# Token shift of an MLP input copied within SBUF, and its first group's stages moved behind the last attention window

## What was changed

The shifted half is copied from X to XS directly, by two DMAs: rows 1 to 127 from rows 0 to 126 of the same tile, and row 0 of tiles 1 to 3 from row 127 of tiles 0 to 2. Row 0 of tile 0 is set to zero once in each layer by VectorE (mzero), and mstat waits for it. The DRAM tensor and mout are gone. For group 0 of a layer, mstat moves from inside step 31 of the windows to the start of step 32, mnorm from place 6 to place 36 of step 32, and mtr from place 20 of step 32 to the start of step 33. The last window's wout and wres stand in their ordinary place in step 33, ahead of the first mup.

```diff
-        if n == 12:
-            out += [("mout", L, 0), ("mout", L, 1)]
+        if n == NU:
+            out += [("mstat", L, 0, 0), ("mstat", L, 0, 1)]
         if n == NU + 1:
-            out += [("mones", L)]
+            out += [("mtr", L, 0, 0), ("mtr", L, 0, 1), ("mones", L)]
...
-            if n == NU - 1 and place == 30:
-                out += [("mstat", L, 0, 0), ("mstat", L, 0, 1)]
-            if n == NU and place == 20:
-                out += [("mtr", L, 0, 0), ("mtr", L, 0, 1)]
-            if n == NU and place == 6:
+            if n == NU and place == 36:
                 out += [("mnorm", L, 0, 0), ("mnorm", L, 0, 1)]
-            if kind in ("wout", "wres") and u == NU - 1:
-                continue
...
 def mlp_first(L):
-    return [("mshift", L, 0), ("mshift", L, 1)]
+    return [("mzero", L), ("mshift", L, 0), ("mshift", L, 1)]
...
-            if (kind, part, b) == ("mup", (0,), 0):
-                out += [("wout", L, NU - 1), ("wres", L, NU - 1)]
...
+            def mzero(L):
+                dve.wait_ge(*filled("wval", L, NU - 1))
+                dve.memset(XS[0:1, :, 0, :], 0.0).then_inc(sem["xs_zero"], 1)
+
             def mstat(L, b, half):
...
                 if half == 0:
+                    if b == 0:
+                        dve.wait_ge(sem["xs_zero"], L + 1)
...
-            def mout(L, b):
+            def mshift(L, b):
                 s = b % 2
                 sp.wait_ge(*drained("wout", L, 4 * b + 3))
-                if L or b >= 2:
-                    sp.wait_ge(sem[f"xs_in{s}"], 32 * (4 * L + b // 2))
-                else:
-                    sp.wait_ge(sem["xd_zero"], 32)
-                sp.dma_start(t["xd"][s, 1:S + 1].rearrange("(i p) d -> p i d", p=P), X[:, b, :, P:D]).then_inc(sem[f"xs_in{s}"], 16)
-
-            def mshift(L, b):
-                s = b % 2
                 if b < 2:
                     sp.wait_ge(*filled("wval", L, NU - 1))
                 else:
                     sp.wait_ge(sem["hn"], 2 * (NB * L + b - 1))
-                sp.wait_ge(sem[f"xs_in{s}"], 32 * (4 * L + b // 2) + 16)
-                sp.dma_start(XS[:, s], t["xd"][s, 0:S].rearrange("(i p) d -> p i d", p=P)).then_inc(sem[f"xs_in{s}"], 16)
+                sp.dma_start(XS[1:P, s], X[0:P - 1, b, :, P:D]).then_inc(sem[f"xs_in{s}"], 16)
+                sp.dma_start(XS[0:1, s, 1:4], X[P - 1:P, b, 0:3, P:D]).then_inc(sem[f"xs_in{s}"], 16)
```

More of the change, by code:

```diff
@@ L230 @@
     (1, "mup", (1,), 0), (1, "mdown", (0,), 1), (1, "mnorm", (1,), -1), (1, "fstore", (1,), 2), (1, "yload", (), 0),
-    (2, "mup", (2,), 0), (2, "mdown", (1,), 1), (2, "mtr", (0,), -1), (2, "fstat", (0,), 1), (1, "mout", (), -3), (2, "mshift", (), -3),
+    (2, "mup", (2,), 0), (2, "mdown", (1,), 1), (2, "mtr", (0,), -1), (2, "fstat", (0,), 1), (2, "mshift", (), -3),
     (3, "mup", (3,), 0), (3, "mdown", (2,), 1), (3, "mtr", (1,), -1), (3, "frstd", (0,), 1),
@@ L238, in mlp_stages @@
 def mlp_stages(L, chores):
-    out = [("mout", L, 2), ("mshift", L, 2), ("mstat", L, 1, 0), ("mstat", L, 1, 1)]
+    out = [("mshift", L, 2), ("mstat", L, 1, 0), ("mstat", L, 1, 1)]
     for n in range(NB + 2):
@@ L347 @@
     ["sq", "sumsq", "sumsq_max", "rnorm", "roped", "qk_normed", "qkt_hi", "expd", "wpv", "q_pad", "recip", "p_scaled", "o_hi"] +
-    ["xd_zero", "xs_in0", "xs_in1", "mstats", "mmean", "mvar", "mrstd", "hn", "ht_hi", "ht_lo", "gate5", "u_hi", "u_lo", "y_in", "x_res",
+    ["xs_zero", "xs_in0", "xs_in1", "mstats", "mmean", "mvar", "mrstd", "hn", "ht_hi", "ht_lo", "gate5", "u_hi", "u_lo", "y_in", "x_res",
      "fstats", "fmean", "fvar", "frstd", "fnormed", "out"]
@@ L1225, in vector @@
             does = dict(begin=begin, split_w=split_w, tr_lo=tr_lo, mix=mix, mix_sum=mix_sum, heads_lo=heads_lo, amax=amax, fold=fold, inv=inv, res=res, stats=stats, norm_last=norm_last, rot=rotations, split_qkv=split_qkv, wzero=wzero,
-                        wtrl=wtrl, wrot=wrot, wsum=wsum, wadd=wadd, wqkl=wqkl, wmax=wmax, wrecip=wrecip, wol=wol, wres=wres, mstat=mstat,
+                        wtrl=wtrl, wrot=wrot, wsum=wsum, wadd=wadd, wqkl=wqkl, wmax=wmax, wrecip=wrecip, wol=wol, wres=wres, mzero=mzero, mstat=mstat,
                         mnorm=mnorm, mup=mup, split_mlp_lo=split_mlp_lo, mones=mones, mtail=mtail, mdown=mdown, fstat=fstat, fnorm=fnorm)
@@ L1575, in load_consts @@
                 sp.dma_start(mk[:], t["c_mask"]).then_inc(sem["mask_in"], 16)
-                for s in range(2):
-                    sp.dma_start(t["xd"][s, 0:1], t["c_mask"][0:1, 0:P]).then_inc(sem["xd_zero"], 16)
                 sp.dma_start(qks[:], t["f_qks"]).then_inc(sem["qks_in"], 16)
@@ L1615, in sync @@
                         load_qkv=load_qkv,
-                        load_mlp=load_mlp, load_consts=load_consts, load_rot=load_rot, mout=mout, mshift=mshift, yload=yload)
+                        load_mlp=load_mlp, load_consts=load_consts, load_rot=load_rot, mshift=mshift, yload=yload)
             for s in STAGES:
@@ L1713 @@
     t["rs"] = nc.dram_tensor("rs", (P, 64), F32, kind="Internal").ap()
-    t["xd"] = nc.dram_tensor("xd", (2, S + 1, P), F32, kind="Internal").ap()
     t["od"] = nc.dram_tensor("od", (2, 4 * P, S), F32, kind="Internal").ap()
```

## The computation

```python
def shift_token(t):
    t1, t2 = jnp.split(t, 2, axis=-1)
    t2 = jnp.pad(t2, ((0, 0), (1, 0), (0, 0)))[:, :-1]
    return jnp.concatenate([t1, t2], axis=-1)

def _layer(x, wqkv, qs, ksc, wo, lg, lb, w1, b1, w2, b2):
    ...
    x = x + o @ wo
    h = shift_token(x)
    mu = h.mean(-1, keepdims=True)
    var = h.var(-1, keepdims=True)
    h = (h - mu) / jnp.sqrt(var + 1e-05) * lg + lb
    h = h @ w1 + b1
    a, g = jnp.split(h, 2, axis=-1)
    h = a * jax.nn.gelu(g, approximate=False)
    x = x + h @ w2 + b2
    return x
```

## Where the time went without the edit

| | |
|---|---|
| median of 3 runs | 2251.81 us |
| lowest and highest | 2236.65 and 2252.33 us |
| the profiled execution's own time | 2236.65 us |
| its span in the profile | 2234.3 us |
| TensorE busy | 2109.7 us (94%) |
| VectorE busy | 1661.7 us (74%) |
| ScalarE busy | 1501.9 us (67%) |
| GpSimd busy | 1327.5 us (59%) |

### Its profile

How to read it: one execution, slowest core, us unless ns; L and a number is a source line. 1 busy time by engine, 2 the same in 40 slices (tenths; PEclk the granted TensorE clock), 3 DMA queues, 4 the chain that set the end, 5 groups by cost and what they waited for, 6 DMA issues and landing times.

```text
span 2234.3 us, 44819 instructions
## 1 busy us (share of the span) xinstructions
PE 2109.7 (94%) x13992; PEld 1475.9 (66%) x13992; DVE 1661.7 (74%) x3987; ACT 1501.9 (67%) x3418; POOL 1327.5 (59%) x1376
## 2 busy tenths in 40 slices
PE   3899999999999999977999999899989999998998
PEld 2544444444444444346888888788878888887887
DVE  4777888777888888747888888656388888886675
ACT  2287777777888888855777777554367777775443
POOL 0344555533334444477888877454378887875775
PEclk7699999999999999999999999999999999999999
DMA  7667677665756666434545455300055554552111
GB/s 154 109 125 147 140 146 137 144 143 124 154 136 155 159 160 137 140 101 105 131 109 115 103 115 110 93 26 6 1 138 116 111 113 107 108 114 62 58 62 43
DMA packets 201337, 248.92 MB, mean 111 GB/s; under 512 B 26584, under 2 KB 119512, under 8 KB 201112
## 3 DMA queue, kind: packets, MB, share of 16 engines
q1 hardware_dynamic: 198552, 237.68, 47.7%
q0 software_dynamic: 2560, 8.39, 1.1%
HBM read 97.47 MB, written 63.44 MB: 72 GB/s over the span
## 4 chain that ended last, share of the span: by engine, by line
PE 77%; DMA 5%; POOL 5%; SPq 4%; ACT 3%; DVE 3%; issue 2%; POOLq 0%; ACTq 0%; DVEq 0%
PE PS L485 14%; PE PS L487 12%; PE PS L486 12%; PE PS L606 9%; PE PS L590 8%; PE PS L573 5%; PE PS L699 5%; PE PS L675 5%; PE PS L684 4%; DMA KS<-hs 3%; PE PS L659 2%; SPq L1496 2%; SPq L1464 1%; ACT PT L827 1%; DMA hs<-HL 1%
## 5 line engine op out<-in xcount | busy, mean ns | idle before, releaser
L1003 DVE TENSOR_REDUCE MX<-PS 128x1 f32<-128x512 f32 x1024 | 642.5, 682 | 167.1 <-PE PS L573 156.9
L827 ACT ACTIVATE PT<-PS 128x512 f32<-128x512 f32 x1024 | 546.2, 599 | 129.5 <-PE PS L590 127.6
L573 PE MATMUL PS<-KS,QS 48*128 48x512 f32 x1024 | 357.0, 454 | 43.7 <-DMA KS<-hs 33.5
L590 PE MATMUL PS<-QS,KS 50*128 50x512 f32 x1024 | 385.5, 456 | 6.4 <-ACT PT L827 6.0
L590 PEld LDWEIGHTS PS<-QS,KS 50*128 50x128 f32 x1024 | 164.9, 187 | 270.5 <-issue 212.3
L1369 POOL TENSOR_TENSOR PB<-PB,RC 128x512 f32<-128x512 f32 (+1 forms) x256 | 250.6, 999 | 48.6 <-DVE RC L1123 48.6
L606 PE MATMUL PS<-PT,VP 128*17 128x512 f32 x2048 | 273.6, 606 | 2.9 <-ACT OT L834 2.9
L890 ACT ACTIVATE PB<-PB,NMf 128x256 f32<-128x256 f32 (+1 forms) x512 | 242.6, 478 | 8.6 <-DVE NMf L1114 8.5
L573 PEld LDWEIGHTS PS<-KS,QS 48*128 48x128 f32 x1024 | 171.5, 192 | 108.0 <-issue 59.3
L1349 POOL TENSOR_TENSOR RI<-RI,mhalf 128x8 f32<-128x8 f32 x128 | 214.1, 1672 | 10.7
L1114 DVE CUSTOM_DVE_ANT_0 PB<-PS,mk 128x256 f32<-128x256 f32 (+1 forms) x512 | 175.7, 385 | 54.4 <-PE PS L675 54.2
(11 more groups left out here) (182 smaller groups left out, 5054.4 us busy)
## 6 DMA issues: line engine op xcount, KB each, us to landing
qT<-QN SPq DMA_DIRECT2D x384, 128.0 KB, 2.4
hs<-HL SPq DMA_DIRECT2D x64, 512.0 KB, 3.8
kT<-kT SPq DMA_DIRECT2D x256, 128.0 KB, 2.5
QS<-hs SPq DMA_DIRECT2D x192, 128.0 KB, 5.9
KS<-hs SPq DMA_DIRECT2D x192, 128.0 KB, 8.0
od<-OT SPq DMA_DIRECT2D x64, 256.0 KB, 5.9
OC<-od SPq DMA_DIRECT2D x32, 256.0 KB
cst<-rs SPq DMA_DIRECT2D x32, 256.0 KB
```

The costliest lines, as they stand in the source:

```text
L573: pe.matmul(PS[:, bank, :], QS[rows, s, h // 2, qt * P:(qt + 1) * P], KS[rows, s, h // 2, :], start=True, stop=True).then_inc(fills("amax" ...
L590: pe.matmul(PS[:, bank, :], KS[rows, s, pair, kt * P:(kt + 1) * P], QS[rows, s, pair, :], start=True, stop=True).then_inc(fills("score", v ...
L827: act.activation(PT[:, kt % 2, 2 * i + half], PS[:, TURNS["score", vb, g, kt, half, i][0], :], ACT.Exp).then_inc(drains("score", vb, g, kt ...
L1003: dve.tensor_reduce(MX[:, vb % 2, h // 8, qt, c:c + 1], PS[:, TURNS["amax", vb, h, qt][0], :], AX, ALU.max).then_inc(drains("amax", vb, h, ...
```

## Expected

TensorE was taken to fill the MLP stage, so only the two seams could move the end. Savings of 1 to 3 us at each, 4 us in all, gave 2248 us, range 2232 to 2256.

## On the chip

Run time went up by 0.84%.

The changed kernel took 2262.34 us (median of 19 runs, 2251.02 to 2275.78) against 2241.96 us for the kernel before in the same comparison (19 runs, 2228.03 to 2256.47). The ratio is 1.0084, with a 95% interval of 1.0062 to 1.0105: a small slowdown, clear of noise. The profiled execution took 2262.3 us.

A forecast was written before the change was run, and what follows sets the result against it.

The forecast's parts named there:

- A gain of 4 us: Both seams from last attention window to first MLP group, one per layer: 1 to 3 us saved at each.
- A shorter copy, one pass within SBUF instead of two through DRAM.: Shifted tokens' copy: worth nothing inside the MLP stage; at the first seam the statistics had waited 0.69 us for it.
- The strongest way to the other side: At the seams: token split and output projection no longer overlap, each seam grows by 3 us, 2258 us.
- Inside the MLP stage the copy is worth nothing.: MLP stage: TensorE is busy 179.74 of 180.00 us, so a shorter copy gains nothing; only the seams can move the end.
- The last softmax no longer waits for statistics and normalization; its scaling starts 4 to 5 us earlier.: Seam: statistics and normalization go behind the last window's softmax, so its last scaling on GpSimd starts 4 to 5 us earlier.
- The sum of 2.7 and 2.1 us: VectorE at the seam: 2.7 us of statistics with their copy wait, and 2.1 us of normalization, no longer ahead of the softmax.
- The token split ends within 1 us of its old time, and the output projection is done by then, so 1 to 3 us are saved at each seam.: Seam: token chain ends within 1 us of before; up-projection starts about when it did, output projection's 1.4 us already done.
- half of three times 1.1 us: Working for the last output projection on TensorE: 12 products, about 1.4 us, since they overlap.

## Review

### Why the prediction was wrong

The prediction was 2248 us, some 4 us faster than before, within 2232 to 2256 us. Measured were 2262.34 against 2241.96 us, a ratio of 1.0084 (1.0062 to 1.0105). It gave 0.94 to a change within 1%, and that is where the ratio lies, but the time is outside the range and the sign is wrong. The ratio's being under 1% owes nothing to the reasoning, which had left out the cost of the copy. By luck the time looks nearer than it is: the forecast started from a median of 2251.81 us over three runs, 9.9 us above that of 19 runs. A gain of 4 us was forecast, and 20.4 us were lost.

**The main cause.** The copy from partitions 0 to 126 into 1 to 127 runs on one of the sixteen DMA engines. While it ran, the DMA engines together moved one piece of 512 bytes every 24.7 ns and were 7.2% busy, about one of sixteen, which makes an estimated 12.5 us for its 508 pieces. The statistics that read the copy started 15.4 us after its issue at the first seam, where those behind the route through DRAM had started 4.2 us after the issue of its last leg. The next copy on the same queue could not issue for 11.07 us meanwhile. At the seams between attention and MLP, VectorE waited 5.4 and 6.4 us for that copy, and everything behind it waited too. With the copy issued as 112 and 15 partitions, and all else as changed, the kernel took 1.0019 of before (0.9972 to 1.0066), and the time lost at the two seams fell from 17.9 to 3.3 us. That ratio's interval overlaps a little with the one of the changed kernel, so the reading rests on the seams in the traces: the wait is gone, and so is the long issue. With the copy alone changed and the stages left in place, the loss at the seams was 23.0 us and the kernel took 1.0078 of before (1.0037 to 1.0118).

**"A shorter copy, one pass within SBUF instead of two through DRAM."** This is the step that failed. I took one pass for less than two, put the copy at nothing and never priced it. The kernel before has no copy over 127 partitions, and I did not ask what differs in one. Fewer passes and no DRAM say nothing about how many engines work at a copy. The strongest way to the other side that I named, the split of the tokens and the output projection no longer overlapping (3 us more at each seam), is not the main cause; it does look like what the order of the stages cost by itself, 5.2 us at the two seams in one profile.

**"Inside the MLP stage the copy is worth nothing."** Right, and even the slow copy was: in 180 us of the second MLP stage TensorE was busy for 179.7 us before and for all of them after. A copy that is ready only 15 us after its issue is still hidden there, because it is issued 21 us and more ahead of the statistics that read it (closest is group 1 of the second MLP: issued at 2038.03 us, its statistics start at 2059.04 us).

**"The last softmax no longer waits for statistics and normalization; its scaling starts 4 to 5 us earlier."** The direction was right, the size too large. With the stages moved and the copy through DRAM kept, the scaling started 3.1 us earlier, counted from the last copies of keys. The sum of 2.7 and 2.1 us left out what else stands ahead of the last reciprocal on VectorE: the residual add of the window before, which waits for that window's output projection on TensorE. The projection ended at 1409.96 us in that run, and the add started at 1410.00 us. The 2.0 us of statistics still stood ahead as well, but within that wait.

**"The token split ends within 1 us of its old time, and the output projection is done by then, so 1 to 3 us are saved at each seam."** Wrong. With only the stages moved the split started 1.8 us later: the inverse deviations stand behind the scaling on GpSimd, the scaling had gained less than forecast, and normalization started 3.0 us later than before. The projection did not fit in ahead of it either, since ScalarE had the copies of the token transposes to do before it copied out the last window's product: that product ended at 1414.66 us and was picked up at 1420.22 us. TensorE stood idle for 4.63 us, did the projection then, and started the MLP 3.6 us later than before, of which 2.7 us are the projection that was now done. (At full clock it takes the 1.4 us that were forecast, from 1423.38 to 1424.78 us before; the working given for it, half of three times 1.1 us, makes 1.65 us.) The two seams cost 5.2 us more than before in that profile, where I had them 4 us cheaper. The run's ratio, 1.0029 (0.9989 to 1.0069), can't tell 5 us from none; it lies below the 1.0084, but the two intervals overlap a little. That the order is not the main cause is told by the seams: 5.2 us against 17.9 us.

**The two parts do not add.** In one profile each, the copy alone costs 23.0 us at the seams and the order alone 5.2 us, but together they cost 17.9 us. With the slow copy, having the statistics behind the last row maxima is a help: VectorE waits 5.43 us at the first seam instead of 10.94 us.

**Part of the loss is clock.** In the changed kernel TensorE was idle for 10.8 us of the 28 at the first seam, and the granted clock of the next 8 us was 0.57; in the 3 us of the last output projection it was 0.50, the lower of its two levels, 1.2 GHz instead of 2.4. The twelve matmuls of the projection then came 0.21 us apart instead of 0.12 and took 2.7 us instead of 1.4. The first of the up-projection came 0.43 us apart instead of 0.23, but the kernel before paid much the same for its own first ones, next to a stretch (1420 to 1425 us) where the granted clock was 0.84. Over both seams TensorE was busy 3.8 us longer with the same matmuls; the other 14.1 us of the 17.9 are added idle time.

### What to carry to other kernels

A shift by one partition makes a copy over 127 partitions, and with the same bytes the partition count decided its time here: split such a copy into a part with a partition count that is a multiple of 16 and a small rest (here 112 and 15, the one split that was tried). When an issue on a DMA queue takes 11 us, look at what was issued ahead of it, not at the slow one itself; and before moving a stage, look for what it will stand ahead of on each engine, also on the ones that only copy results out.

### What the runs showed of the hardware

- The DMA that ran on one engine held up the next issue on its queue. Behind all sixteen copies of 127 partitions in the changed kernel the 1.5 KB copy took 10.84 to 12.94 us to issue, and with the two copies swapped a 512 KB load of a table took 11.72 us, where the large copy itself issued in 0.7 us. The slow instruction in the trace is the innocent one. The Trainium skill, page "Perfetto Trace Analysis", section "DMA Instruction — HWDGE (DVE, Sync)", says that the profiled time of an issue covers waiting for and using the descriptor generator, not the movement of data; the 0.76 us shown for a copy whose reader could start only 15.4 us after its issue agree.
- One DMA engine moved pieces of 512 bytes from SBUF to SBUF in 24.7 ns each, 21 GB/s, over the 9.5 us of the slow copy that were looked at.
- Splitting 127 partitions into 112 and 15 brought the issue behind them down from 11.07 to 0.77 us, and the loss at the two seams from 17.9 to 3.3 us.
- Left open: the spread copy still lost 3.3 us at the seams, near the 5.2 us that the order alone lost. Each figure is of one profile, so whether all of it is the order, and whether the copy within SBUF gains 2 us over the one through DRAM, was not settled.
